# State-space scan over 32 images: states kept in pairs, and the residual sum moved from VectorE to TensorE and ScalarE

### Which function is being tuned?

```python
def mamba_layer(x, ...):                       # 32 images, L = 56*56 = 3136 tokens, 64 channels
    xz = einsum('bld,ed->ble', xs, in_proj_w)  # 128 for u, 128 for the gate
    u = silu(causal_conv(u, conv_w) + conv_b)  # D_INNER = 128
    dt, Bm, Cm = split(einsum('bld,ed->ble', u, x_proj_w), [16, 32])
    delta = softplus(dt @ dt_proj_w.T + dt_proj_b)
    deltaA = exp(einsum('bld,dn->bldn', delta, A))         # D_STATE = 16
    deltaBu = einsum('bld,bln,bld->bldn', delta, Bm, u)
    def step(state, inp):
        dA, dBu, c_t = inp
        state = dA * state + dBu
        return state, einsum('bdn,bn->bd', state, c_t)
    _, ys = lax.scan(step, init, ...)
    y = (ys + u * D) * silu(res)
    out = einsum('ble,de->bld', y, out_proj_w)
    # the hybrid network adds the layer's normalised input as the residual: x + out
```

### Which lines change?

The states of a chunk are laid out in pairs: partitions 0 to 63 hold an even state and partitions 64 to 127 the odd one next to it, for one half of the 128 channels; step n takes half n % 2 of the channels. A spread of B or C now serves two steps, with a selector whose left and right half pick different states. delta and delta*u of a chunk are brought into that layout by eight DMAs within SBUF (`lay_out`), issued by SyncE, and A_log is loaded in it. The even step's input term goes to a new PSUM tile `pD`, the odd step's stays in place in `pB`. VectorE multiplies the term of step j + 1 ahead of the scan of step j. `sum_states` adds the two halves of a product with `halves_m` into 64 rows of `pY`. The residual rows are added into the output projection's PSUM tile by an identity matmul, and ScalarE copies the sum to `xres` where VectorE added it. The places of the projections, SiLU and softplus among the steps move: for example the projections of u and z are made two chunks ahead, at steps 11 to 13.

```diff
             keep(S.lim_m[:, 0:1], ALU.is_ge, S.NP - 1, [[0, 1]], -1, 0.0)
             keep(S.lim_m[:, 1:2], ALU.is_ge, -S.NP, [[0, 1]], 1, 0.0)
             for part in range(3):
-                keep(S.sel_bc[:, :, :], ALU.not_equal, -2 * N_ST * part, [[-1, 2 * N_ST], [0, P]], 1, 1.0)
+                keep(S.sel_bc[:, :, :].rearrange("p m (s c) -> p m s c", s=2), ALU.not_equal, -2 * N_ST * part,
+                     [[-2, N_ST], [-1, 2], [0, C]], 1, 1.0)
...
-                load(S.alog[:, :], A["L1_conv_A_log"])
+                for half in range(2):
+                    for odd in range(2):
+                        load(S.alog[C * odd:C * odd + C, :].rearrange("p (m h) -> p m h", h=2)[:, :, half],
+                             A["L1_conv_A_log"][C * half:C * half + C, :].rearrange("p (m o) -> p m o", o=2)[:, :, odd])
                 load(S.outw[:, :], A["L1_conv_out_proj_w"])
...
-    NPR = 7
-    C_AHEAD = 3
+    NPR, NCP = 7, 4
...
         dA = sb("dA", [P, NDA, CH])
-        cs, prod = sb("C", [P, NPR, CH]), sb("hC", [P, NPR, CH])
...
-                          for n in ("pB", "pC", "pY", "pJ"))
+        pB, pD, pJ = ([ctx.enter_context(nc.psum_tensor(f"mb_{n}{i}", [P, 512], F32)) for i in range(2)]
+                      for n in ("pB", "pD", "pJ"))
+        pC, pY = (ctx.enter_context(nc.psum_tensor(f"mb_{n}", [P, 512], F32)) for n in ("pC", "pY"))
...
+        def term(j):
+            return (pB if j % 2 else pD)[j // 2 % 2][:, 0:CH]
 
...
+            def lay_out(b, q):
+
+                g, s = NCH * b + q, SLOT[q]
+                sp.wait_ge(delta_r, g + 1)
+                for half in range(2):
+                    for odd in range(2):
+                        sp.dma_start(delta2[C * odd:C * odd + C, s, half, :], delta[C * half:C * half + C, :])\
+                            .then_inc(delta_d[half], 16)
+                sp.wait_ge(du_r, g + 1)
+                for half in range(2):
+                    for odd in range(2):
+                        sp.dma_start(du2[C * odd:C * odd + C, s, half, :], du[C * half:C * half + C, :])\
+                            .then_inc(du_d[half], 16)
+
...
             def decay(b, j):
                 q, n = j // N_ST, j % N_ST
-                if n == 0:
-                    a.wait_ge(delta_r, NCH * b + q + 1)
+                if n < 2:
...
                 after(a, scan_r, T * b + j - NDA + 1)
-                a.activation(dA[:, j % NDA, :], delta[:, SLOT[q], :], ACT.Exp, scale=S.Aneg[:, n:n + 1]).then_inc(exp_r, 1)
-
-            def copy_c(b, j):
-                after(a, prod_r, T * b + j - NPR + 1)
-                a.wait_ge(c_r, T * b + j + 1)
-                a.activation(cs[:, j % NPR, :], pC[j % 2][:, 0:CH], ACT.Copy).then_inc(cs_r, 1)
+                a.activation(dA[:, j % NDA, :], delta2[:, SLOT[q], n % 2, :], ACT.Exp, scale=S.Aneg[:, n:n + 1]).then_inc(exp_r, 1)
+
+            def copy_c(b, m):
+                M = PAIRS * b + m
+                after(a, prod_r, 2 * (M - NCP) + 2)
+                a.wait_ge(c_r, M + 1)
+                a.activation(cs[:, m % NCP, :], pC[:, 0:CH], ACT.Copy).then_inc(cs_r, 1)
+
+            def residual(b, q):
+                a.wait_ge(out_ps, NCH * b + q + 1)
+                a.activation(xres[:, cols(q)], pJ[0][0:C, 0:CH], ACT.Copy).then_inc(added, 1)
 
             def step(b, j, prev, more):
                 q, n = j // N_ST, j % N_ST
-                to_copy, to_decay = later(b, j + C_AHEAD - 1, more), later(b, j + AHEAD, more)
+                to_copy = pair_ahead(b, (j + 1) // 2, more) if n % 2 else None
+                to_decay = later(b, j + AHEAD, more)
                 if to_copy:
                     copy_c(*to_copy)
                 if to_decay:
                     decay(*to_decay)
-                nxt = next_chunk(b, q, more)
-                if nxt and n in (4, 5, 6):
-                    sigmoid(*nxt, n - 4)
-                if nxt and n in (9, 10, 11):
-                    part_bc(*nxt, n - 9)
-                if nxt and n in (10, 11):
-                    softplus(*nxt, n - 10)
+                nxt = chunk_ahead(b, q, 1, more)
+                if nxt and n < 3:
+                    sigmoid(*nxt, n)
+                if nxt and n in (5, 6):
+                    softplus(*nxt, n - 5)
+                if nxt and n in (7, 9, 11):
+                    part_bc(*nxt, (n - 7) // 2)
+                before = chunk_before(b, q, prev)
+                if before and n == 13:
+                    residual(*before)
                 at = N_ST * (q - 2) + n
                 if more and 0 <= at < 4 * NCH and at % 2 == 0:
                     (relu_norm if at % 4 else levels)(b + 1, at // 4)
-                if more and (q, n) == (5, 6):
+                if more and (q, n) == (5, 4):
                     rstd(b + 1)
-                if more and q == 5 and n >= 9:
-                    normalise(b + 1, n - 9)
+                if more and (q, n) in NORM_AT:
+                    normalise(b + 1, NORM_AT[q, n])
 
...
             def clamp_z(b, q):
-                v.wait_ge(z_ps, NCH * b + q + 1)
+                g = NCH * b + q
+                after(v, z_r, g)
+                v.wait_ge(z_ps, g + 1)
                 v.tensor_scalar(xm[:, 1, :], pJ[1][:, 0:CH], CLAMP, None, ALU.max).then_inc(zc_r, 1)
 
             def project_delta(b, q):
                 g = NCH * b + q
                 v.wait_ge(sp_l, g + 1)
-                v.scalar_tensor_tensor(delta[:, SLOT[q], :], pJ[1][:, 0:CH], 0.0, spl[:, :], ALU.max, ALU.add)\
+                v.scalar_tensor_tensor(delta[:, :], pJ[1][:, 0:CH], 0.0, spl[:, :], ALU.max, ALU.add)\
                     .then_inc(delta_r, 1)
 
             def input_term(b, j):
                 q, n = j // N_ST, j % N_ST
-                if n == 0:
-                    v.wait_ge(du_r, NCH * b + q + 1)
-                v.wait_ge(b_r, T * b + j + 1)
-                wide = pB[j % 2][:, 0:CH]
-                v.tensor_tensor(wide, du[:, SLOT[q], :], wide, ALU.mult).then_inc(dbu_r, 1)
+                if n < 2:
+                    v.wait_ge(du_d[n], 32 * (NCH * b + q + 1))
+                if n % 2 == 0:
+                    v.wait_ge(b_r, PAIRS * b + j // 2 + 1)
+                    after(v, scan_r, T * b + j - 3)
+                else:
+                    v.wait_ge(dbu_r, T * b + j)
+                v.tensor_tensor(term(j), du2[:, SLOT[q], n % 2, :], pB[j // 2 % 2][:, 0:CH], ALU.mult).then_inc(dbu_r, 1)
 
             def scan(b, j):
                 q, n = j // N_ST, j % N_ST
@@ -1207,7 +1252,7 @@
                 after(v, prod_r, J - N_ST + 1)
                 if q > 0:
                     v.wait_ge(scan_r, J - N_ST + 1)
-                v.tensor_tensor_scan(h[:, n, :], dA[:, j % NDA, :], pB[j % 2][:, 0:CH],
+                v.tensor_tensor_scan(h[:, n, :], dA[:, j % NDA, :], term(j),
                                      h[:, n, CH - 1:CH] if q > 0 else 0.0, ALU.mult, ALU.add).then_inc(scan_r, 1)
 
...
@@ -1215,38 +1260,32 @@
                 after(v, out_ps, g)
                 v.wait_ge(z_r, g + 1)
...
                 v.wait_ge(yD, g + 1)
-                v.tensor_tensor(yv[:, :], Z[:, UZ_SLOT[q], :], pY[q % 2][:, 0:CH], ALU.mult).then_inc(gated, 1)
-
-            def add(b, q):
-                v.wait_ge(xres_in, 16 * b + 16)
-                v.wait_ge(out_ps, NCH * b + q + 1)
-                xr = xres[:, cols(q)]
-                v.tensor_tensor(xr, xr, pJ[0][0:C, 0:CH], ALU.add).then_inc(added, 1)
+                v.tensor_tensor(yv[:, :], Z[:, UZ_SLOT[q], :], pY[:, 0:CH], ALU.mult).then_inc(gated, 1)
 
             def step(b, j, prev, more):
                 q, n = j // N_ST, j % N_ST
-                input_term(b, j)
+                nxt = later(b, j + 1, more)
+                if nxt:
+                    input_term(*nxt)
                 scan(b, j)
-                before, nxt = chunk_before(b, q, prev), next_chunk(b, q, more)
-                if nxt and n == 2:
-                    clamp_u(*nxt)
-                if nxt and n == 3:
-                    clamp_z(*nxt)
-                if before and n == 5:
+                before, nxt, second = chunk_before(b, q, prev), chunk_ahead(b, q, 1, more), chunk_ahead(b, q, 2, more)
+                if before and n == 3:
                     gate(*before)
-                if nxt and n == 12:
+                if nxt and n == 5:
                     project_delta(*nxt)
-                if before and n == 13:
-                    add(*before)
+                if second and n == 11:
+                    clamp_z(*second)
+                if second and n == 13:
+                    clamp_u(*second)
                 if more and q == 4 and n % 2 and n < 2 * NCH:
                     statistics(b + 1, n // 2)
                 if more and (q, n) == (4, 15):
                     moments(b + 1)
-                if more and (q, n) == (5, 5):
+                if more and (q, n) == (5, 1):
                     variance(b + 1)
```

(174 more changed lines are left out.)

1 line of the change is left out of this document (added).

### What did one profiled run look like?

One profiled execution on the slowest core, in us unless ns is written; L12 is line 12 of the kernel. 1 busy time (PEld: TensorE's weight loads), 2 busy tenths in 40 slices (PEclk: granted clock), 3 DMA queues, 4 the chain that ended last, 5 costly groups with the idle time before them and its releaser, 6 DMA issues. The chain is left out here.

```text
span 14594.0 us, 178711 instructions
## 1 busy us (share of the span) xinstructions
PE 11611.0 (80%) x45014; PEld 5147.0 (35%) x45014; DVE 10352.0 (71%) x14236; ACT 8432.0 (58%) x14685; POOL 5906.8 (40%) x5256
## 2 busy tenths in 40 slices
PE   3524888888888888888888887888488887999999
PEld 1211333333333333333333333433224554343433
DVE  5546999999999998999999994444623333666666
ACT  1335777777777777777777774444245554444444
POOL 3502666666666666666666662222122221000000
PEclk9766999999999999999999999999798887999999
DMA  3312000000000000000000001111072110000000
GB/s 132 146 65 95 13 14 18 9 18 9 18 9 18 18 9 18 9 18 9 18 13 14 18 5 51 40 54 51 21 238 81 45 45 29 21 26 26 21 26 18
DMA packets 85010, 551.57 MB, mean 38 GB/s; under 512 B 14912, under 2 KB 45051, under 8 KB 45051
## 3 DMA queue, kind: packets, MB, share of 16 engines
q1 hardware_dynamic: 78320, 515.26, 11.2%
q0 software_dynamic: 2304, 25.69, 0.4%
q10 hardware_dynamic: 3434, 1.14, 0.0%
HBM read 310.03 MB, written 206.32 MB: 35 GB/s over the span
## 5 line engine op out<-in xcount | busy, mean ns | idle before, releaser
L1423 POOL TENSOR_TENSOR mb_hC<-mb_state,mb_C 128x448 f32<-128x448 f32 x3584 | 4053.3, 1134 | 2379.1 <-DVE mb_state L1210 2124.2
L1210 DVE TENSOR_TENSOR_SCAN mb_state<-mb_dA,mb_state,mb_pB 128x448 f32<-128x448 f32 x3072 | 3523.9, 1147 | 363.2 <-DVE mb_pB L1200 73.8
L1346 PE MATMUL mb_pY<-mb_hC,ident 128*128 128x448 f32 x7168 | 3410.4, 557 | 101.8 <-DVE mb_yv L1218 100.9
L1094 ACT ACTIVATE mb_dA<-mb_delta,Aneg 128x448 f32<-128x448 f32 x3584 | 2380.9, 664 | 197.0 <-DVE mb_delta L1191 197.0
L1200 DVE TENSOR_TENSOR mb_pB<-mb_du,mb_pB 128x448 f32<-128x448 f32 x3584 | 2192.0, 612 | 188.2 <-PE mb_pB L1333 120.4
L1099 ACT ACTIVATE mb_C<-mb_pC 128x448 f32<-128x448 f32 x3584 | 1918.3, 535 | 608.3 <-PE mb_pC L1339 511.4
L1333 PE MATMUL mb_pB<-mb_bc,sel_bc 96*128 96x448 bf16 x3584 | 1297.0, 362 | 904.5 <-DVE mb_state L1210 886.3
L1346 PEld LDWEIGHTS mb_pY<-mb_hC,ident 128*128 128x128 f32 x7168 | 1406.5, 197 | 356.3 <-DVE mb_yv L1218 123.3
L1339 PE MATMUL mb_pC<-mb_bc,sel_bc 96*128 96x448 bf16 x3584 | 1299.5, 363 | 270.4 <-ACT mb_C L1099 265.3
L2544 DVE TENSOR_TENSOR me_hid<-me_hid,me_pW 128x896 f32<-128x896 f32 x896 | 973.2, 1086 | 711.3 <-PE me_pW L2334 539.4
L2422 ACT ACTIVATE me_hid<-me_pH,moe_b 128x896 f32<-128x896 f32 x896 | 854.8, 1004 | 840.2 <-PE me_pH L2324 837.0
(11 more groups left out here) (490 smaller groups left out, 17779.2 us busy)
## 6 DMA issues: line engine op xcount, KB each, us to landing
xe_x<-in_x_dram SPq DMA_DIRECT2D x16, 1568.0 KB, 6.5
dw_x<-in_x_dram SPq DMA_DIRECT2D x16, 1568.0 KB, 9.1
h_conv<-dw_h SPq DMA_DIRECT2D x16, 1568.0 KB, 6.1
hs_h<-h_conv SPq DMA_DIRECT2D x16, 1568.0 KB, 7.9
h_pointwise<-pw_h POOLq DMA_DIRECT2D x16, 1568.0 KB, 5.4
h2s_h<-h_pointwise SPq DMA_DIRECT2D x16, 1568.0 KB, 7.5
mb_raw<-h_pointwise SPq DMA_DIRECT2D x32, 784.0 KB, 10.1
mb_xres<-mb_x SPq DMA_DIRECT2D x32, 784.0 KB, 6.0
```

Of the source, the lines that this page charges most:

```text
L1094: a.activation(dA[:, j % NDA, :], delta[:, SLOT[q], :], ACT.Exp, scale=S.Aneg[:, n:n + 1]).then_inc(exp_r, 1)
L1210: v.tensor_tensor_scan(h[:, n, :], dA[:, j % NDA, :], pB[j % 2][:, 0:CH], h[:, n, CH - 1:CH] if q > 0 else 0.0, ALU.mult, ALU.add).then_in ...
L1346: pe.matmul(pY[q % 2][:, 0:CH], S.ident[:, :], prod[:, j % NPR, :], start=(n == 0), stop=False)\
L1423: g.tensor_tensor(prod[:, j % NPR, :], h[:, j % N_ST, :], cs[:, j % NPR, :], ALU.mult).then_inc(prod_r, 1)
```

### What were the times without the change?

| | |
|---|---|
| profiled execution, own time | 14595.63 us |
| span of its trace | 14594.0 us |
| granted TensorE clock, mean | 0.923 |
| busy over the span | PE 11611.0 (80%), DVE 10352.0 (71%), ACT 8432.0 (58%), POOL 5906.8 (40%) |
| L1423 POOL product, x3584 | 4053.3 us, mean 1134 ns |
| L1346 PE `sum_states`, x7168 records (two to a state) | 3410.4 us |
| L1094 ACT `decay`, x3584 | 2380.9 us, mean 664 ns |
| L1099 ACT `copy_c`, x3584 | 1918.3 us, mean 535 ns |
| L1333 PE `spread_b`, x3584 | 1297.0 us |
| L1339 PE `spread_c`, x3584 | 1299.5 us |
| L1000 keep of the residual, SP queue, x32, 784 KB | 6.0 us from issue to landing |

### What was expected?

VectorE, busy 910 of 1000 us, was taken to bound the Mamba stage. Gains of 600, 50, 90 and 110 us, ideally 850, less 110 us for TensorE's burst, led to 13850 us predicted, range 13600 to 14120.

### Did it help?

Change in run time: +4.2%.

The changed kernel takes 15202.51 us (median of 4 runs, 15183.95 to 15211.22) against 14574.81 us for the kernel before: a ratio of 1.0425, 95% interval 1.0412 to 1.0438. It is 628 us slower, where 725 us faster had been forecast.

The account below looks back on a forecast made before the run.

Parts of the forecast that it names:

- VectorE gains where the next input term is multiplied ahead of the scan: Mamba stage, VectorE: about 1.60 us a step, 600 us over 3584 steps, some 50 more in each image's first chunk.
- The idle time ahead of the input terms: VectorE, mostly waiting for B: half of 105.7 us in 4000 goes, about 90 us over the stage.
- The halved spreads and copies of C let TensorE and ScalarE keep up: Each step: about 0.36 us off TensorE, 0.27 off ScalarE; no end moves alone, but both keep up at 1.85 us.
- TensorE's burst at steps 10 to 13 costs VectorE 0.5 us a chunk: Steps 10 to 13: VectorE's two clamps wait for TensorE's projections and identity matmul, a loss of 110 us.
- The residual sum leaves VectorE: VectorE, 224 times: the sum of 0.587 us less 0.08 of overlap goes, 110 us gained.
- The eight DMAs of a chunk stay hidden: Layout DMAs: five steps or more to land, against 6.0 us for a far larger transfer, so they should stay hidden.
- The way to the other side: Late in each chunk: new relays make all engines wait some 4.5 us, 1000 us, for 14750 us; chance of slower 0.04.

### Why was the prediction wrong?

The forecast was 13850 us (13600 to 14120) and faster; measured were 15202.51 us, 4% slower than before.

**The main cause is TensorE's clock.** The change takes half of the spreads from TensorE, 0.36 us a step, and halves its sums of the products, 0.46 us a step, as the sums of two steps now run at the same time in the two halves of `pY`. It also lets TensorE wait for a scan at every second step only; the mean wait for a scan grew from 0.68 to 1.73 us. With both, the granted clock of the Mamba stage fell from 0.97 to 0.71. The dense bursts, output projection, identity matmul and projections at steps 10 to 13, delta projection and skip at 2 and 3, then ran for the most part at the lower level (0.50), where an output projection takes 1.75 us by its record against 0.97 at the higher level, and VectorE stood for them for 7.5 us in each of 224 chunks, 1680 us. With nothing but spare matmuls of zeros put into TensorE's waits the clock was back at 0.98 and the same kernel took 14157.07 us, 1045 us less, although TensorE did more. Within one kernel, with fewer spare matmuls (14524.65 us, clock 0.90), two neighbouring chunks with the same burst cost VectorE 4.00 us ahead of `clamp_z` at the low clock and 1.30 us at the high one.

What of the change lowers the clock stays open in part. A load lighter by 0.19 us a step in the old order didn't do it: with the spreads of C cut to 16 of 448 columns in the kernel before the clock was 0.95 and the time 14604.94 us. But the change takes 0.82 us a step, and that load in the old order was not run. Nor does the length of the waits do it alone: with VectorE's waits for TensorE moved one step later, and with each spread done twice, TensorE's mean wait for a scan was nearly the same, 1.18 and 1.23 us, and the clock 0.72 and 0.82.

In the Trainium skill, "TensorE: Matmul & The Clock Gate", section "HAM oscillation — how this bites in real kernels", every group of a kernel's matmuls waits for a DMA first and so starts at the lower clock each time. The trace shows the same pattern with another wait: TensorE waits for VectorE's scans, 3.2 us at the longest, and the bursts that begin at 6026 and 6066 us both start at 0.50.

Step by step:

- *VectorE gains where the next input term is multiplied ahead of the scan: 600 us.* Right in kind and somewhat too small. A step took 1.57 us from scan to scan where 1.60 was expected and 1.76 measured before. From 1.76 to 1.57 us are 680 us over 3584 steps. The idle time ahead of the input terms fell from 105.7 us in 119.9 chunks to 10.8 us in 110.8, some 175 us over the stage where 90 was forecast, and the sum that left VectorE is 110 us: 965 us by these terms. The stage itself without its waits for TensorE would be 8061 - 1680 = 6380 us against 7444, a gain of about 1060 us where 850 was forecast.
- *The halved spreads and copies of C let TensorE and ScalarE keep up.* Here the prediction failed. It took TensorE's durations at full clock and counted less work as more room; it had 0.36 us a step less for TensorE and left out the 0.46 us of the halved sums. With less work and longer waits TensorE lost its clock, 0.71 against 0.97, and its bursts came later for VectorE and not sooner.
- *TensorE's burst at steps 10 to 13 costs VectorE 0.5 us a chunk.* The place was right, for `clamp_z` waited there; the size was wrong. The term of 110 us measured 1680 us, 7.5 us a chunk. Even with the clock held at 0.98 the waits were 2.7 us a chunk, 600 us over 224 chunks: 1.7 us ahead of `clamp_z` and 1.0 us ahead of the gate, which the prediction hadn't named. A part of these 600 us can be the spare matmuls' own. The order is the second cause. With VectorE's three waits one step later and the clock still at 0.72 the kernel took 14743.84 us, 459 us less.
- *The residual sum leaves VectorE: 110 us gained.* In place of about 0.5 us on VectorE stood an identity matmul of 1.86 us in the burst that VectorE was waiting for. With the sum back on VectorE the kernel took 14877.81 us, 325 us less than the changed kernel, and still more than before.
- *The eight DMAs of a chunk stay hidden.* Right: they land 2.3 us after issue (median), and VectorE stood only 10.8 us in 4000 ahead of its input terms.
- *The way to the other side, about 4.5 us a chunk, through late relays.* The waits were 7.5 us and the mechanism was another: no relay came late, TensorE did. (The 14750 us given for this way leave out the 110 us of the burst; with them the sum is about 14850.)

Set out as a sum: 14575 us before, 1060 gained on VectorE, 600 lost with the clock held, 1080 lost on top through the clock make 15195 us, against 15202.51. The 1060 us are what is left of the stage's measured time once the waits are taken off, so that the sum closes by itself and is no second proof; the independent number is the 1045 us of the run with the clock held.

### What carries over to other kernels?

TensorE's clock followed its load here, from 0.71 to 0.98 with nothing but spare work, so taking work off it isn't free: look in windows of a few microseconds at what the granted clock does after each of its waits, and price the burst that follows at the lower level. Filling its waits with spare matmuls can be worth more than the work saved: here 1045 us, which turned a kernel 4% slower than before into one 3% faster. And before an instruction of the bounding engine is set behind a burst of another, add up that burst in program order and give it the steps it needs.

### What did the runs show of the hardware?

- In the changed kernel the clock fell to 0.50 between 6018 and 6020 us, right behind a wait of 2.45 us for a scan. It came back between 6038 and 6040 us, after a burst that had kept TensorE busy nearly without a break from 6026 us on. A burst can thus run almost whole at the lower level.
- The longest wait for a scan was 3.2 us, about that of the kernel before (3.1 us), whose clock held at 0.97. The longest wait of a kernel doesn't tell its clock.
- Matmuls of zero weights hold the clock up: 0.98 with them and 0.71 without.
- Two fp32 sums with 64 output rows each, into the two halves of one PSUM tile, took 0.97 us together by their records at a clock of 1.00 (6001.39 us, changed kernel), where one sum with 128 rows took 0.92 us (kernel before).
- Two VectorE instructions that depend on nothing recent overlap in the records: the input term starts 1.06 us after a scan of 1.13 to 1.15 us, and the scan 0.51 us after an input term of 0.60; with the dependency in between the latter was 0.70 us. The Trainium skill, "Perfetto Trace Analysis", section "Optimizing Scalar/DVE Operations", says that the write-acknowledgement half of an instruction's latency overlaps with the next instruction. The trace agrees that there is an overlap, of 0.07 to 0.09 us, and shows 0.19 us lost from start to start where the scan depends on the term just ahead.
